# Six-stage decoder on one core: each stage prepares the next stage's normalised, turned rows itself

## The chip, the cores and the metric

One NeuronCore of a Trainium2 chip runs the whole program. The metric is the device time of one execution in microseconds (us); less is better.

## The reference, cut to what matters

`x` is 4 sequences of 1024 rows of 512 float32 values. Six sublayers follow each other, and every one adds its result to `x` and begins with the same layer norm:

```
x = x + window_attention(layernorm(x))         # 16 heads, keys within 16 rows
x = x + block_attention(layernorm(x), ctx)     # 16 heads, own and previous block of 128 keys
x = x + expert_ffn(layernorm(x))               # top 2 of 8 experts of rank 16
x = x + band_attention(layernorm(x))           # one head of 512, keys within 128 rows
x = x + cross_attention(layernorm(x), ctx)     # 16 heads of 64, all 1024 keys
x = x + fp8_ffn(layernorm(x))                  # rows rounded to fp8, one 512x512 matrix
layernorm(x) = (x - mean) / sqrt(var + 1e-5)   # per row of 512
```

## The kernel before, in words

A stage is one function. It works through the 4 sequences b = 0..3, and a sequence is 8 tiles of 128 rows (t = 0..7). Between stages the rows live in DRAM (`x_after_...`). Tile names begin with the stage: `wa_`, `ba_`, `ef_`, `bd_`, `ca_`, `ff_`. Products are made of two float16 parts, high and low (`TERMS`, three matmuls for one).

A stage needs its normalised rows as `n.xt[0]`, `n.xt[1]`: features on the partitions, rows along the free dimension, high and low part. For the first sequence an **opening block** (`open_sublayer`) makes them while nothing else of the stage can run: SP loads 8 tiles of rows (L302), DVE takes moments (`norm_stats` L145, `norm_aggregate`), POOL the inverse root, DVE writes the normalised rows (L167), PE turns them with four 128x128 float32 transposes per tile (`norm_flip` L200), ACT writes the high part (L209), DVE the low part (L215). The same block loads and splits the stage's weights (L330, L351). Then comes a second block, the main one. All engines meet in a barrier between blocks. For sequences 1 to 3 the same norm is made inside the main block, between the attention steps of the sequence before (rows by POOL in window, block and band attention, by DVE in the other two); in cross attention the turning is a DMA (`dma_start_transpose` from `ca_xh` to `ca_xt`, L1655). In window, block, expert and band stages sequences 0 to 2 are a hardware loop (`sequences`) and sequence 3 stands behind it.

The end of a sequence in window, block and expert stage is the **out projection**: PE makes tile t in one of four banks (L392; it waits for the residual add of tile t - 3), DVE adds it to the residual rows in `ring` (L403), SP stores the rows (`stream_rows` L250) and loads the next sequence's rows into the same slot. In the band stage the tiles go through one pipeline. PE: `score(t+1)`, `flip(t)`, `weigh(t-1)`. DVE: `residual(t-1)` L1453, `maxima(t+1)` (L1440 to L1447), reciprocal of t, low part of the turned probabilities of t (L1480). ACT: exponential of t (L1415), high part of t (L1420). The last tile of a sequence ends with `residual(7)`. Cross attention goes in 64 steps per sequence, two heads of a row tile each, with the projections of later heads put beside fixed steps. It turns its probabilities by DMA (`ca_pt`, L1663), two per step, all issued by SP. Its weights (`ca_w`) are split on POOL in the expert stage's main block (L1060 to L1072), and its own `wo` in its opening block.

Queues are in program order on each engine: a DMA stands in SP's queue behind every wait that SP's program puts before it.

## Time and profile before

| | |
|---|---|
| median of 3 runs | 3933.62 us (3915.23 to 3938.9) |
| the profiled execution | 3928.19 us |
| its span | 3926.5 us, mean granted TensorE clock 0.920 |
| busy over the span | PE 3189.5 us (81%), DVE 2749.5 (70%), ACT 2315.5 (59%), POOL 886.3 (23%) |
| DMA queue of SP | 496.65 MB, 57.6% of 16 engines |

The six stages lie one after another in the span: window attention from 0 to 758.7, block attention to 1325.6, expert stage to 1534.1, band attention to 1954.6, cross attention to 3741.8, fp8 stage to the end. Each of these times is the end of the last residual add of a stage. The span starts with the first instruction; the profiled execution's own time is 1.7 us more.

### The profile page before, as it was taken

The numbers are of one execution on the slowest core, as the hardware profiler recorded it, in microseconds if no ns is written. First come the engines' busy times: TensorE is split into PE (matmuls) and PEld (weight loads), VectorE is DVE, ScalarE is ACT, GpSimd is POOL, SyncE is SP. The second block draws the span as 40 slices with busy tenths as digits, with TensorE's granted clock in tenths as the row PEclk, the third lists the DMA queues.
The fourth block names the chain that finished last, engine by engine and source line by source line (L and its number), as shares of the span: only waits on it lengthen the run. The fifth ranks groups of instructions, "written<-read, shape, count | busy, mean of one in ns | idle before, by whom it ended". The sixth has DMA issues, their size and how long they took to land. (4 is left out here: it accounts for less than half of the span.)

```text
span 3926.5 us, 80363 instructions
## 1 busy us (share of the span) xinstructions
PE 3189.5 (81%) x31035; PEld 1891.3 (48%) x31184; DVE 2749.5 (70%) x3971; ACT 2315.5 (59%) x4346; POOL 886.3 (23%) x1462
## 2 busy tenths in 40 slices
PE   6999999788999644999868887888798879988734
PEld 3646465555566432444444554455445444555411
DVE  4737364676697466344268996798778987898678
ACT  3727364485686212233257886688767876788534
POOL 2212120053331042222012232222312232222122
PEclk9999999889999776999979999999999999999966
DMA  3020110223121355122169999999999999999843
GB/s 110 2 66 21 47 45 1 100 109 131 51 83 45 111 198 178 67 71 73 38 168 207 186 188 182 216 188 189 193 203 195 188 199 179 196 191 192 163 142 128
DMA packets 1198676, 514.39 MB, mean 131 GB/s; under 512 B 1102548, under 2 KB 1103572, under 8 KB 1196248
## 3 DMA queue, kind: packets, MB, share of 16 engines
q1 hardware_dynamic: 1195080, 496.65, 57.6%
q0 software_dynamic: 3216, 12.58, 0.9%
q8 instruction: 250, 4.10, 0.4%
q14 instruction: 130, 1.06, 0.1%
HBM read 169.38 MB, written 65.01 MB: 60 GB/s over the span
## 5 line engine op out<-in xcount | busy, mean ns | idle before, releaser
L1913 DVE SCALAR_TENSOR_TENSOR ca_halves<-ca_probs,ca_inv,ca_halves 128x1024 f16<-128x1024 f32 x512 | 654.6, 1278 | 168.3 <-ACT ca_halves L1842 163.3
L1842 ACT ACTIVATE ca_halves<-ca_probs,ca_inv 128x1024 f16<-128x1024 f32 x512 | 585.7, 1144 | 159.7 <-DMA ca_pt<-ca_halves 156.4
L1907 DVE TENSOR_REDUCE ca_neg_max<-banks 128x1 f32<-128x1024 f32 x512 | 622.6, 1216 | 68.6 <-PE banks L1727 68.1
L1834 ACT ACTIVATE ca_probs<-banks,ca_neg_max 128x1024 f32<-128x1024 f32 x512 | 567.8, 1109 | 107.0 <-DVE ca_neg_max L1907 104.6
L1727 PE MATMUL banks<-ca_kt,ca_qt 64*128 64x512 f16 x3072 | 388.1, 387 | 133.5 <-ACT ca_probs L1834 127.5
L1747 PE MATMUL banks<-ca_pt,ca_v 128*64 128x256 f16 x6144 | 390.9, 278 | 8.8 <-DMA ca_pt<-ca_halves 7.9
L1747 PEld LDWEIGHTS banks<-ca_pt,ca_v 128*64 128x64 f16 x6144 | 320.9, 111 | 114.4 <-issue 99.1
L1688 POOL TENSOR_SCALAR ca_inv<-ca_total 128x1 f32<-128x1 f32 x512 | 99.5, 194 | 1182.6 <-ACT ca_probs L1834 1180.6
L1727 PEld LDWEIGHTS banks<-ca_kt,ca_qt 64*128 64x128 f16 x3072 | 134.4, 95 | 326.6 <-issue 126.2
L1691 POOL TENSOR_TENSOR ca_inv<-ca_inv,ca_minus_one 128x1 f32<-128x1 f32 x512 | 281.0, 549 | 42.6
L596 ACT ACTIVATE ba_probs<-banks,ba_neg_max 128x256 f32<-128x256 f32 (+1 forms) x512 | 194.0, 475 | 88.5 <-DVE ba_neg_max L618 87.2
L1716 PE MATMUL banks<-ca_w,ca_ct 128*128 128x128 f16 x3072 | 196.4, 228 | 58.5 <-issue 37.5
L1716 PEld LDWEIGHTS banks<-ca_w,ca_ct 128*128 128x128 f16 x3072 | 186.2, 102 | 79.0 <-issue 74.0
L1708 PE MATMUL banks<-ca_xt,ca_w 128*128 128x512 f16 x768 | 193.0, 405 | 36.5 <-issue 19.4
L1708 PE MATMUL banks<-ca_ct,ca_w 128*128 128x512 f16 x768 | 179.5, 384 | 26.4 <-DVE ca_kt L1895 24.1
L596 ACT ACTIVATE wa_probs<-banks,wa_neg_max 128x128 f32<-128x128 f32 x704 | 191.3, 399 | 14.7 <-DVE wa_neg_max L618 14.6
L1783 PE MATMUL banks<-ca_wo,ca_ot 128*128 128x512 f16 x768 | 171.2, 379 | 10.2 <-DVE ca_ring L1901 5.3
L643 DVE TENSOR_TENSOR ba_pt<-banks,ba_pt 128x512 f16<-128x512 f32 x240 | 154.5, 682 | 17.7 <-ACT ba_pt L609 17.4
L618 DVE TENSOR_REDUCE ba_neg_max<-banks 128x4 f32<-128x1024 f32 (+1 forms) x128 | 146.6, 1146 | 24.2 <-PE banks L510 24.2
L529 PE MATMUL banks<-ident,ba_probs 128*128 128x128 f32 x960 | 138.8, 286 | 7.3 <-DVE ba_pt L643 4.0
L609 ACT ACTIVATE ba_pt<-banks 128x512 f16<-128x512 f32 x240 | 133.8, 622 | 18.4 <-PE banks L529 17.6
L1708 PEld LDWEIGHTS banks<-ca_xt,ca_w 128*128 128x128 f16 x768 | 73.9, 103 | 146.0 <-issue 55.5
(317 smaller groups left out, 5635.5 us busy)
## 6 DMA issues: line engine op xcount, KB each, us to landing
ca_w<-ca_w_parts SPq DMA_DIRECT2D x32, 768.0 KB, 5.5
wa_x<-in_x SPq DMA_DIRECT2D x32, 256.0 KB, 5.3
wa_ring<-in_x SPq DMA_DIRECT2D x32, 256.0 KB, 2.9
x_after_window_attention<-wa_ring SPq DMA_DIRECT2D x32, 256.0 KB, 2.0
ba_x<-x_after_window_attention SPq DMA_DIRECT2D x32, 256.0 KB, 5.2
ba_kt_stage<-in_ctx_t SPq DMA_DIRECT2D x4, 2048.0 KB, 8.0
ba_v_stage<-in_ctx SPq DMA_DIRECT2D x4, 2048.0 KB, 14.0
ba_ring<-x_after_window_attention SPq DMA_DIRECT2D x32, 256.0 KB, 2.9
```

The source lines that it names most:

```text
L596: act.activation(self.probs[:, u % 2, j, g, k0:], self.psum[:, 2 * (u % 2) + j, g * width + k0:(g + 1) * width], ACT.Exp, bias=self.neg_ma ...
L643: dve.tensor_tensor(lo, self.bank(group, f), hi, ALU.subtract).then_inc(self.flip_lo, 1)
L1691: pool.tensor_tensor(inv[:, at], inv[:, at], minus_one[:, :], ALU.pow).then_inc(inverted, 1)
L1708: last = pe.matmul(psum[:, bank, :], w[:, turn % 2, m, p, k, :], src[q][:, k, cols], start=(j == 0), stop=(j == 3 * KC - 1))
L1716: last = pe.matmul(psum[:, bank, cols], ct[p][:, k, t * P:(t + 1) * P], w[:, turn % 2, 2, q, k, :], start=(j == 0), stop=(j == 3 * KC - 1))
L1727: last = pe.matmul(psum[:, 2 * ((2 * step + h) % SLOTS) + half, :], qt[a][p][r, t * P:(t + 1) * P], kt[a][q][r, half * HALF:(half + 1) * H ...
L1747: last = pe.matmul(psum[r, OUT_BANK, 0:2 * P], v[turn % 2][q][:, kb, r], pt[:, first:first + 2, h, NT * p + kb, :], start=(kb == 0 and (p, ...
L1783: last = pe.matmul(psum[:, SPARE, :], ot[p][:, k, t * P:(t + 1) * P], wo[q][:, k, :], start=(j == 0), stop=(j == 3 * PAIRS - 1))
L1834: act.activation(probs[:, slot, :], scores(i), ACT.Exp, bias=neg_max[:, slot:slot + 1], accum_out=total[:, slot:slot + 1]).then_inc(exped, 1)
L1842: act.activation(halves[:, slot, 0, :], probs[:, slot, :], ACT.Copy, scale=inv[:, slot:slot + 1]).then_inc(split_hi, 1)
L1907: dve.tensor_reduce(out=neg_max[:, slot:slot + 1], in_=scores(i), axis=X_AXIS, op=ALU.max, negate=True).then_inc(maxed, 1)
L1913: dve.scalar_tensor_tensor(out=halves[:, slot, 1, :], in0=probs[:, slot, :], scalar=inv[:, slot:slot + 1], in1=halves[:, slot, 0, :], op0= ...
```

## The change

The opening blocks of the block, expert, band and cross stages are gone, and so is the norm inside their main blocks. Window attention and the fp8 stage still make their norm themselves (class `Norm`); the other four have only residual rows (`Residual`) and receive tokens (`Arrivals`) from DRAM tensors `ba_tokens`, `ef_tokens`, `bd_tokens`, `ca_tokens`, float16, both parts, 256 KB per tile in two runs of 1 KB per partition.

- The stage before writes them (class `Tokens`). Once the residual add of tile t is done, DVE takes the moments, POOL the inverse root (window stage: times the query scale), DVE writes the normalised rows, ACT the high and POOL the low half, SP turns both halves with one transposing DMA of 128x1024 float16 and stores the result with a second DMA. Rows, halves and turned tiles have two slots each. A transposing DMA waits until the store of the tile two before has landed.
- Weights of the block, expert and band stages are loaded and split at the start of their main blocks; the block stage starts with two tiles of context. In the band stage the V projection comes before the merging of the query and key weights. The bias of V is added to the residual rows by POOL, where one matmul per tile had added it.
- The splitting of the cross stage's weights moves from POOL in the expert stage to POOL in the band stage, in pieces of 512 columns, and now includes `wo`.
- The cross stage's residual ring has 8 slots, not 4.
- The expert stage projects sequence b + 1 between the turning of b and its out projection, with two banks for the projection.
- The hardware loops are gone: all four sequences are written out.

The diff, cut to its core:

```diff
+def tokens_moments(dve, k, b, t):
+    i = NT * b + t
+    dve.wait_ge(k.n.res_ready, i + 1)
+    dve.bn_stats(k.stats[:, t, :], k.n.ring[:, t, :]).then_inc(k.measured, 1)
+    dve.wait_ge(k.measured, i + 1)
+    dve.memset(k.fence[:, :], 0.0)
+    dve.bn_aggr(k.mv[:, t, :], k.stats[:, t, :]).then_inc(k.moments, 1)
+def tokens_rstd(pool, k, b, t):
...
+    pool.wait_ge(k.moments, i + 1)
+    pool.tensor_tensor(rstd, k.mv[:, t, 1:2], consts.eps[:, 0:1], ALU.add).then_inc(k.eps_added, 1)
...
+        pool.tensor_tensor(rstd, rstd, consts.minus_half[:, 0:1], ALU.pow).then_inc(k.rstd_ready, 1)
+def tokens_rows(dve, k, b, t):
+    i = NT * b + t
+    dve.wait_ge(k.rstd_ready, i + 1)
+    if i >= 2:
+        dve.wait_ge(k.high, i - 1)
+        dve.wait_ge(k.low, i - 1)
+    dve.tensor_scalar(k.rows[:, t % 2, :], k.n.ring[:, t, :], k.mv[:, t, 0:1], k.rstd[:, t:t + 1],
+                      ALU.subtract, ALU.mult).then_inc(k.made, 1)
+def tokens_high(act, k, b, t):
+    act.wait_ge(k.made, i + 1)
+    if i >= 2:
+        act.wait_ge(k.turn_done[t % 2], 16 * (i // 2))
+    act.activation(k.halves[:, t % 2, 0, :], k.rows[:, t % 2, :], ACT.Copy).then_inc(k.high, 1)
+def tokens_low(pool, k, b, t):
+    pool.wait_ge(k.high, NT * b + t + 1)
+    pool.tensor_tensor(k.halves[:, t % 2, 1, :], k.rows[:, t % 2, :], k.halves[:, t % 2, 0, :],
+                       ALU.subtract).then_inc(k.low, 1)
+def tokens_turn(sp, k, b, t):
+    sp.wait_ge(k.high, i + 1)
+    sp.wait_ge(k.low, i + 1)
+    if i >= 2:
+        sp.wait_ge(k.kept[t % 2], 16 * (i // 2))
+    sp.dma_start_transpose(k.turned[:, t % 2, :, :], k.halves[:, t % 2, :, :].rearrange("p q d -> p (q d)")
+                           ).then_inc(k.turn_done[t % 2], 16)
+def tokens_keep(sp, k, b, t):
+    sp.wait_ge(k.turn_done[t % 2], 16 * ((NT * b + t) // 2 + 1))
+    sp.dma_start(k.kept_in[b * P:(b + 1) * P, :, t, :],
+                 k.turned[:, t % 2, :, :].rearrange("p (q k) c -> p q (k c)", q=2)).then_inc(k.kept[t % 2], 16)

 def stream_rows ... def sequence(b, follows):
+        for t in range(NT + 2):
             if t < NT:
+                if beside is not None:
+                    beside(b, t, follows)
+                sp.wait_ge(n.res_ready, NT * b + t + 1)
+                sp.dma_start(tokens_in(x_out, b, t), n.ring[:, t, :]).then_inc(n.stored[t], 16)
+            if 1 <= t <= NT:
+                tokens_turn(sp, k, b, t - 1)
+            if t >= 2:
+                tokens_keep(sp, k, b, t - 2)
+                sp.wait_ge(n.stored[t - 2], 16 * b + 16 * (n.turn + 1))
+                if follows:
+                    sp.wait_ge(k.made, NT * b + t - 1)
+                    load_residual(sp, n, x_in, b + 1, t - 2)

+def out_projection_vector(dve, n, o, k, b):
     for t in range(NT):
+        residual_add(dve, n, o, b, t)
+        tokens_moments(dve, k, b, t)
+        if t >= 1:
+            tokens_rows(dve, k, b, t - 1)

 window, block (act):   local.scalar(act, b, ...)
+                    for t in range(NT if not ahead else NT - 1):
+                        tokens_high(act, k, b, t)

 band (act), behind the high part of the turned probabilities of t:
-                        if ahead:
-                            norm_high(act, n, b + 1, t, NORM_BANKS[t % 2])
+                        if t >= 2:
+                            tokens_high(act, k, b, t - 2)
 band (dve), between maxima(b, t + 1) and the reciprocal of t:
+                        if t >= 1:
+                            tokens_moments(dve, k, b, t - 1)
+                        if t >= 2:
+                            tokens_rows(dve, k, b, t - 2)
 band (pe):
-                        pe.matmul(bank, consts.ones[:, 0:P], bv[:, :],
-                                  start=False, stop=True).then_inc(projected, 1)
 band (pool), per sequence:
+                    load_wide(b)
+                    for t in range(NT):
+                        pool.tensor_tensor(rows, rows, bv[:, :], ALU.add).then_inc(biased, 1)
+                    for i in range(5):
+                        split_wide(b, i)
+                    for t in range(NT):
+                        tokens_rstd(pool, k, b, t)
+                        if t >= 1:
+                            tokens_low(pool, k, b, t - 1)
+                        if t in (1, 3, 5):
+                            split_wide(b, 5 + t // 2)
+                    store_wide(b)
+                    tokens_low(pool, k, b, NT - 1)
 expert (pe):
+                    if follows:
+                        project(b + 1)
+                    pe.wait_ge(flip_lo, FLIPS * (b + 1))
 cross (sp), at the end of a sequence (context, then tokens; two tiles a step):
+                    if b + 1 < B and BATCH - 10 <= s < BATCH - 6:
+                        for t in range(2 * (s - (BATCH - 10)), 2 * (s - (BATCH - 10)) + 2):
+                            a.load(sp, b + 1, t)
 def sequences(engine, body):
-    with engine.Fori(0, B - 1) as b:
-        body(b, True)
-    body(B - 1, False)
+    for b in range(B):
+        body(b, b + 1 < B)
```

## Rows read from the trace of the kernel before

**Rows 1.** Windows of joins and cross attention: busy PE, PEld, DVE, ACT, POOL, clock, DMA share

```profile
758.70:796.40 37.70, 8.54 (x32) 6.00 (x34) 17.20 (x34) 9.83 (x16) 6.55 (x9) 0.56 0.69 245
1325.50:1362.00 36.50, 8.66 (x32) 5.86 (x32) 16.52 (x37) 5.93 (x11) 2.02 (x4) 0.56 0.39 137
1534.10:1587.60 53.50, 23.43 (x188) 13.71 (x188) 25.98 (x47) 13.23 (x18) 3.87 (x8) 0.65 0.54 189
1954.60:1988.60 34.00, 8.56 (x33) 5.91 (x34) 19.50 (x35) 8.15 (x10) 1.96 (x3) 0.54 0.65 239
2600.00:2700.00 100.00, 81.04 (x868) 49.46 (x867) 91.35 (x102) 80.16 (x118) 25.64 (x66) 0.98 1.04 189
```

**Rows 2.** Timeline of the band stage, one tile of sequence 3, without its norm

```profile
1929.37 0.75 DVE L1453 SCALAR_TENSOR_TENSOR bd_ring<-banks,bd_total,bd_ring 128x512 f32<-128x512 f32 x1 [2.83 <-PE banks L1370]
...
1931.08 0.54 DVE L1480 TENSOR_TENSOR bd_pt<-banks,bd_pt 128x384 f16<-128x384 f32 x1
1931.13 0.58 ACT L1415 ACTIVATE bd_probs<-banks,bd_shift 128x384 f32<-128x384 f32 x1 [3.28 <-DVE bd_shift L1447]
...
1932.24 2.10 PE L1370 MATMUL banks<-bd_v,bd_pt 128*128 128x512 f16 x9
...
1934.45 0.75 DVE L1453 SCALAR_TENSOR_TENSOR bd_ring<-banks,bd_total,bd_ring 128x512 f32<-128x512 f32 x1 [2.83 <-PE banks L1370]
```

**Rows 3.** Costliest groups: POOL's power of one column, mean ns

```profile
L1691 POOL TENSOR_TENSOR ca_inv<-ca_inv,ca_minus_one 128x1 f32<-128x1 f32 x512 | 281.0, 549 | 42.6
```

**Rows 4.** Instructions of tile ca_xh, ns min/median/max

```profile
L1655 SPq DMA_TRANSPOSE ca_xt<-ca_xh x48: 1189/1260/2015, 2335.6 to 3268.5; - x48
L1880 ACT ACTIVATE ca_xh<-ca_xn x24: 612/627/631, 2327.2 to 3255.2; 128x512 f16<-128x512 f32 x24
L1698 POOL TENSOR_TENSOR ca_xh<-ca_xn,ca_xh x24: 1152/1362/2031, 2327.9 to 3255.9; 128x512 f16<-128x512 f32 x24
```

**Rows 5.** DMA issues: KB of each, median us from issue to landing

```profile
ca_w<-ca_w_parts SPq DMA_DIRECT2D x32, 768.0 KB, 5.5
...
x_after_window_attention<-wa_ring SPq DMA_DIRECT2D x32, 256.0 KB, 2.0
...
ca_pt<-ca_halves SPq DMA_TRANSPOSE x512, 4.6
...
ca_xt<-ca_xh SPq DMA_TRANSPOSE x48, 2.7
```

**Rows 6.** Timeline of SP's queue at the first join: start, us, DMA

```profile
761.86 1.30 SPq L302 DMA_DIRECT2D ba_x<-x_after_window_attention  x3
```

**Rows 7.** Timeline of DVE in the expert stage: the first gate

```profile
1377.54 0.18 DVE L1158 TENSOR_REDUCE ef_top<-ef_gh 128x8 f32<-128x64 f32 x1
```

**Rows 8.** Timeline of DVE in block attention: first maxima and first add, sequences 1, 3

```profile
938.32 1.29 DVE L618 TENSOR_REDUCE ba_neg_max<-banks 128x4 f32<-128x512 f32 x2 [2.40 <-PE banks L510]
...
1052.37 0.69 DVE L403 SCALAR_TENSOR_TENSOR ba_ring<-banks,ba_ring 128x512 f32<-128x512 f32 x1 [5.39 <-PE banks L392]
...
1205.97 0.69 DVE L618 TENSOR_REDUCE ba_neg_max<-banks 128x4 f32<-128x512 f32 x1 [0.18 <-PE banks L510]
...
1306.73 0.69 DVE L403 SCALAR_TENSOR_TENSOR ba_ring<-banks,ba_ring 128x512 f32<-128x512 f32 x1 [4.60 <-PE banks L392]
```

**Rows 9.** Timeline of PE: the bias matmul of a V tile

```profile
1590.32 0.39 PE L1303 MATMUL banks<-bd_bv,ones 33*128 33x512 f16 x1
```

**Rows 10.** Timeline of DVE in cross attention: first residual add of sequences 1, 2, 3

```profile
2857.11 0.69 DVE L1901 SCALAR_TENSOR_TENSOR ca_ring<-banks,ca_ring 128x512 f32<-128x512 f32 x1 [0.55 <-PE banks L1783]
...
3292.97 0.69 DVE L1901 SCALAR_TENSOR_TENSOR ca_ring<-banks,ca_ring 128x512 f32<-128x512 f32 x1 [1.52 <-PE banks L1783]
...
3693.11 0.69 DVE L1901 SCALAR_TENSOR_TENSOR ca_ring<-banks,ca_ring 128x512 f32<-128x512 f32 x1 [0.55 <-PE banks L1783]
```

**Rows 11.** Instructions of tile ef_xn, ns min/median/max

```profile
L167 DVE TENSOR_SCALAR ef_xn<-ef_x,ef_mv,ef_rstd x32: 533/546/3218, 1347.3 to 1506.8; 128x512 f32<-128x512 f32 x32
```

**Rows 12.** Timeline of POOL in the expert stage: splitting of the cross stage's weights

```profile
1444.29 3.65 POOL L1066 TENSOR_SCALAR ef_cw<-ef_cw 128x4096 f32<-128x4096 f32 x1
```

More of the change, by code:

```diff
@@ L124, in __init__, with tile, tiles, load @@
         self.xt_hi, self.xt_lo = sem(f"{tag}_xt_hi"), sem(f"{tag}_xt_lo")
-        self.res_ready = sem(f"{tag}_res_ready")
-    def residual_rows(self, engine, b, t):
-        slot, turns = t % self.slots, NT // self.slots
-        engine.wait_ge(self.ring_loaded[slot], 16 * turns * b + 16 * (t // self.slots + 1))
-        return self.ring[:, slot, :]
+class Arrivals:
+    def __init__(self, sb, sem, tag, source, slots=1):
+        self.source = source.rearrange("r (q t c) -> r q t c", q=2, t=NT)
+        self.slots = slots
+        self.xt = sb(f"{tag}_xt", [P, slots, 2, NT, KC, P], F16)
+        self.loaded = [[sem(f"{tag}_xt_loaded{s}_{t}") for t in range(NT)] for s in range(slots)]
+    def tile(self, p, b, t):
+        return self.xt[:, b % self.slots, p, t, :, :]
+    def tiles(self, p, b, first, last):
+        return self.xt[:, b % self.slots, p, first:last, :, :]
+    def load(self, sp, b, t):
+        sp.dma_start(self.xt[:, b % self.slots, :, t, :, :].rearrange("p q k c -> p q (k c)"),
+                     self.source[b * P:(b + 1) * P, :, t, :]).then_inc(self.loaded[b % self.slots][t], 16)
+    def wait(self, engine, b, t):
+        engine.wait_ge(self.loaded[b % self.slots][t], 16 * (b // self.slots + 1))
@@ new lines, with __init__ @@
+class Tokens:
+    def __init__(self, sb, sem, tag, n, kept_in, scale=None):
+        self.n, self.scale = n, scale
+        self.kept_in = kept_in.rearrange("r (q t c) -> r q t c", q=2, t=NT)
+        self.stats, self.mv = sb(f"{tag}_tok_stats", [P, NT, 6], F32), sb(f"{tag}_tok_mv", [P, NT, 2], F32)
+        self.rstd, self.fence = sb(f"{tag}_tok_rstd", [P, NT], F32), sb(f"{tag}_tok_fence", [P, 1], F32)
+        self.rows = sb(f"{tag}_tok_rows", [P, 2, D], F32)
+        self.halves = sb(f"{tag}_tok_halves", [P, 2, 2, D], F16)
+        self.turned = sb(f"{tag}_tok_turned", [P, 2, 2 * KC, P], F16)
+        self.measured, self.moments = sem(f"{tag}_tok_measured"), sem(f"{tag}_tok_moments")
+        self.eps_added, self.powered = sem(f"{tag}_tok_eps_added"), sem(f"{tag}_tok_powered")
+        self.rstd_ready, self.made = sem(f"{tag}_tok_rstd_ready"), sem(f"{tag}_tok_made")
+        self.high, self.low = sem(f"{tag}_tok_high"), sem(f"{tag}_tok_low")
+        self.turn_done = [sem(f"{tag}_tok_turned{i}") for i in range(2)]
+        self.kept = [sem(f"{tag}_tok_kept{i}") for i in range(2)]
@@ L274, in stream_rows @@
     sequences(sp, sequence)
+    for slot in range(2):
+        sp.wait_ge(k.kept[slot], 16 * (B * NT // 2))
 def open_sublayer(nc, tag, n, x_in, jobs, biases=(), also_load=None):
@@ L979, in sequence @@
                             next_context(b, t)
+                    for t in range(NT if not ahead else NT - 1):
+                        tokens_high(act, k, b, t)
+                act.wait_ge(ctx_begun, 32)
+                for t in range(EARLY):
+                    split_high(act, t)
                 act.wait_ge(ctx_loaded, 32)
-                for t in range(NT):
+                for t in range(EARLY, NT):
                     split_high(act, t)
@@ L1045, in _, with before_stores @@
             def _(sp):
-                stream_rows(sp, n, x_in, x_out)
+                sp.dma_start(wga_stage[:, :, 0:E], view(dram["l0_g"])).then_inc(w_loaded, 16)
+                sp.dma_start(wga_stage[:, :, E:GA], view(dram["l0_a"])).then_inc(w_loaded, 16)
+                sp.dma_start(wb_stage[:, :, :], view(dram["l0_b"])).then_inc(w_loaded, 16)
+                for t in range(NT):
+                    a.load(sp, 0, t)
+                for t in range(NT):
+                    a.load(sp, 1, t)
+                for t in range(NT):
+                    load_residual(sp, n, x_in, 0, t)
+                def before_stores(b, follows):
+                    if b + 2 < B:
+                        sp.wait_ge(projected, NT * (b + 1))
+                        for t in range(NT):
+                            a.load(sp, b + 2, t)
+                stream_rows(sp, n, x_in, x_out, k, before=before_stores)
             @block.gpsimd
```

696 lines of the change are left out of this document (371 added, 325 removed).

## The prediction

> **What bounds the kernel now.** I read the windows view over the whole span first, then the timeline of each engine at the joins, the DMA issues last. No engine bounds the whole: PE is 81% busy, and what ends last changes with the stage. The reader should see three things. At the joins from one stage to the next the work stands nearly still [rows 1]: between the last residual add of a stage and the first main matmul of the next lie 37.7, 36.5, 53.5 and 34.0 us, in which PE is busy for 8.5, 8.7, 23.4 and 8.6. In cross attention, 45% of the span, DVE is 91% busy, PE 81, ACT 80 and the DMA engines full (share 1.04). In band attention the tile goes round one chain of waits, every 5.08 us [rows 2]. Call T the start of a stage's last residual add (0.7 us before its end); from T the joins are 38.4, 37.2, 54.2 and 34.7.
>
> **The new chain behind a tile.** After its residual add a tile needs: moments on DVE, 0.9 (0.7 as in `norm_stats`, rest estimated), the root on POOL, about 1.0 (0.55 [rows 3] and a short add), rows on DVE 0.55, high half 0.63, low half 1.36, the transposing DMA, the store. A 512-column transposing DMA holds SP 1.26 and lands after 2.7, one of 2048 columns lands after 4.6 [rows 4, 5]; 1024 columns are put between, at 3.3. The store is priced by the rows' store, 2.0 [rows 5]. The last tile alone takes 0.7 + 0.9 + 1.0 + 0.55 + 0.63 + 1.36 + 3.3 + 2.3 = 10.7 us from T.
>
> But tiles queue. In SP's program the transposing DMA of tile i - 1 is followed by the store of turned tile i - 2, and the next transposing DMA waits until that store has landed. So the chain's pace is at least 1.26 + 2.0 = 3.3 us a tile. If the store can't land before the transposing DMA issued ahead of it, it is 3.3 + 1.5 = 4.8. I take 3.8, nearer to the lower end, because the rows' store, the same 256 KB, is the nearest row, and add something for the residual store and load of every tile in the same queue. PE makes out tiles every 2.6 us, so the chain falls behind: its first transposing DMA is issued at R0 + 6.7 (R0 the first add), its eighth 7 x 3.8 later, at R0 + 33.3. T is R0 + 18.1, and the stage ends at T + 15.2 + 3.3 + 2.3 = T + 20.8. The barrier to the next block costs 1.2 (in the old kernel T + 0.7 + 2.0, first load at T + 3.9 [rows 5, 6]), so the next stage's first load is issued at T + 22.
>
> **The joins.** Window to block: 1.3 MB land in about 6.5 (768 KB take 5.5 [rows 5]), then one split on ACT and two on POOL, 3.1: first matmul at T + 31.6 for 38.4: -7. Without the lag it is -17. Block to expert: small weights 4.5 and their splits 2.6, first matmul at T + 29 for 37.2, and the first gate, at T + 52.7 [rows 7] in the old kernel, no longer waits for the second sequence's rows to be loaded and measured, some 7 more: -15. Expert to band: T + 22.5, one matrix of 1 MB 5.5, splits 1.9 and 2.3, a bubble of 1.3 before the merge: 33.5 for 38.6 (54.2 without the merge's 15.6, which stays): -5. Band to cross: tiles come slowly there, no lag; the end is POOL's last store of split weights, T + 12.4, barrier, then 2.8 MB in about 11: 24.6 for 34.7: -10. Together -37.
>
> **Window attention.** Its norm stays. Between sequences ACT comes late by up to 5 us for the projections, but PE has eight banks there and needs no evacuation for 10 us: 0. If the chain is slower than 4, this cover is gone.
>
> **Block attention.** From first maxima to first residual add sequence 1 takes 114.0 and sequence 3, which makes no norm and no next context, 100.8 [rows 8]. DVE is the chain of a step, and the norm's low halves (8 x 0.6) and moments (8 x 0.7) are in it; the context's splits are ACT's and stay, 3. So the norm goes with -10 in each of three sequences: -30. The loop's way back: sequence 1's first maxima came after 2.40 us idle, sequence 3's, which follows without a branch, after 0.18 [rows 8]: -2 twice, -4. The Trainium skill's page "Runtime: NRT & Kernel Launch", section "Instruction fetch mechanics", says that a taken branch breaks the sequential prefetch and stalls; by that rule this row would be the price of each of the loops, and the trace agrees here. Against it: ACT must write the high halves of tiles 0 to 6 before its first exponential, and the seventh waits for the fifth's transposing DMA, R0 + 6.7 + 4 x 3.8 + 3.3 + 0.6 = T + 7.7 where the first exponential had started some 4 after T: +3.7 x 3 = +11. Sum -23.
>
> **Expert stage.** From the first gate to the end of the last add it takes 156.6 [rows 1, 7]. New: gate 6.1; then PE turns and projects the next sequence before the out projection, first add at gate + 14.9; 7 tiles of DVE work at 2.4 (add 0.7, moments 0.9, rows 0.55, waits) 16.8; the tail of the moments 2.3; ACT late with exponential and turned halves 2.5: 36.5 x 3, and 27.6 for the last: 137. -19. The slow weight splitting on POOL, behind which the old norm stood, is gone from here.
>
> **Band attention.** 32 bias matmuls of 0.39, overlapping a little, 0.35 each, in a PE-bound phase [rows 9]: -11. PE's norm transposes are worth nothing: sequence 3, without them, has the same pace. The new orders cost: from `residual(t-1)` (time 0) DVE has made the shift and ACT starts the exponential of t + 1 at 1.76 [rows 2]. Now ACT's program puts the high half of tile t - 2 before that exponential; it waits for rows t - 2, which DVE makes only after the moments of t - 1: 1.64 + 0.9 + 0.55, ACT starts at 3.1, the exponential at 3.7, 1.95 later. Everything behind (flip, weigh, next residual) moves with it: 5.08 becomes 7.0. It strikes t = 2 to 6, so 5 x 1.95, and 0.3 and 1.4 for tiles 1 and 7 by the low part's start [rows 2]: +11.5 a sequence, +46. Weights, biases and splitting on POOL hide below the 40 us of projections. Sum +35.
>
> **Cross attention.** First adds lie 435.9 and 400.1 us apart [rows 10]. Of the 35.8 the last sequence also lacks six projections, 6 x 2.6; some 20 are the norm's: rows, stats, 8 x 1.3 on a DVE that is 91% busy, 8 x 0.63 on ACT, 2 MB of loads and 16 transposing DMAs on full DMA engines. Not all of it is on the path; I take 13. The new loads of tokens, 2 MB, come together with 2 MB of context at steps 54 to 57, where step 56 is already the slowest: +4. -9 (bounds -19 and 0) x 3 = -27.
>
> **Sum.** -37 - 23 - 19 + 35 - 27 = -71. The profiled execution took 3928.2, so 3857; the median of the runs is 5 higher. I predict 3859.
>
> **Rivals.** (a) The chain is hidden: if the store lands in 1.3, its pace is PE's 2.6. The joins end at T + 10.7 (3 x -10), ACT isn't late (-11, -3): 3815. For it: the lower bound, 3.3, is not far. Against: 2.0 is the shortest landing of the rows. (b) The band's wait is smaller because ACT or DVE gets ahead: -46 at most: 3813. Against: both orders are fixed in the program. (c) The other side, slower: the chain's DMAs follow one another, transposing 3.3, then store, residual store and residual load about 1 each, pace 6.2. Each us of pace costs 7 in three joins, 4 in three sequences of window, block and expert stage, 57 in all. From 5.1 on the change gains nothing; at 6.2 it is +137: 3996. For it: in cross attention the rows' queue is full. Against: here a tile has 2.6 us of its own. (d) DVE's rows are held up by POOL. The same instruction took 0.55 in the median and 3.22 beside POOL's 3.65 [rows 11, 12]. Now each of 128 such rows stands beside POOL's low halves of 1.36: in the expert stage up to 32 x 1.36, half of it 22; in the band chain, beside the root, 20 x 0.7; and the rest in pace: +50, 3910. The Trainium skill's page "SBUF — State Buffer", section "Who interferes with whom", states that whoever of the two issues first keeps the shared port pair for the whole instruction; this rule speaks against the change, the trace agrees with it, and by it alone the case is (d).
>
> **How the numbers follow.** Mine 0.43, (a) 0.22, (b) 0.10, (c) 0.12, (d) 0.13. The range reaches to (a) with cross attention at its better bound, 3785, and above (d) to 3930; (c) and the sum of (a) and (b) stay out. A measurement of this kernel can tell about 1% (39 us) from no change. Mine, (a) and (b) are faster by more than that, less 0.03 for mine missing it: 0.72. (d) and the near part of the others 0.16; (c) 0.12.
>
> **What would show it.** Right: in the band stage residual adds 7.0 apart, ACT's idle before its high half ended by DVE; transposing DMAs of the window stage 3.8 apart at its end and no opening block; in block attention 104 from first maxima to first add. Wrong: band tiles still 5.1 apart (b); transposing DMAs 2.6 apart (a) or over 5 (c); rows on DVE over 1 us (d). Cross attention is the largest unknown: if the token loads hold up step 56, its 27 vanish.

## The result, and the profile after

The changed kernel takes 3908.9 us (median of 17 runs) where the kernel before takes 3924.3 (17 runs on the same chip): ratio 0.9958, interval 0.9945 to 0.9972. That is 15 us gained; the forecast, 3859 us, was 69 below the profiled execution of the kernel before. Its profiled execution has a span of 3907.1 us, 19.4 less than before. One of the six runs of e11_all below was in a slower state of the chip (granted clock 0.88) and is left out of its figures. The stages, each from last residual add to last residual add (read in DVE's timeline), tell where the forecast failed:

```
stage      before    after   change  forecast
window      758.0    756.7     -1.3      0
block       566.9    589.4    +22.5    -30   (join -7, steps -23)
expert      208.5    182.0    -26.5    -34   (join -15, rest -19)
band        420.4    459.1    +38.7    +30   (join -5, V bias -11, orders +46)
cross      1787.3   1735.1    -52.2    -37   (join -10, rest -27)
```

One stage, block attention, is 52.5 us off. The other four are within 16 each. Cross attention alone gave 15.2 more than forecast, as much as the whole gain: with it as forecast, the change would have won nothing.

First the joins, windows of the kernel after from the end of a stage's last residual add to the next stage's first main matmul (columns as in [rows 1]), and the same stretch of cross attention:

```profile
757.40:790.40 33.00, 0.00 (x0) 0.03 (x1) 1.96 (x5) 4.08 (x7) 9.71 (x17) 0.55 0.67 199
1346.84:1375.10 28.26, 0.00 (x0) 0.00 (x0) 3.21 (x7) 3.06 (x5) 4.63 (x8) 0.58 0.60 174
1528.82:1561.30 32.48, 0.00 (x1) 0.03 (x1) 4.26 (x6) 3.80 (x4) 6.29 (x12) 0.50 0.66 193
1987.91:2017.73 29.82, 0.00 (x0) 0.03 (x1) 2.85 (x6) 1.26 (x2) 4.53 (x7) 0.50 0.71 242
...
2600.00:2700.00 100.00, 83.11 (x880) 50.40 (x878) 87.52 (x87) 80.67 (x119) 24.39 (x66) 0.97 1.07 189
```

The joins shrank by 4.7, 8.2, 21.0 (of which 15.6 is the merge, now behind the V projection) and 4.2, and PE does nothing at all in them. From T, the start of the last add, the first matmuls come 33.7, 29.0, 33.2 and 30.5 later; forecast were 31.6, 29, 33.5 and 24.6.

SP's queue at the end of the window stage (start, us, DMA) shows the new chain:

```profile
756.62 1.26 SPq L253 DMA_TRANSPOSE wa_tok_turned<-wa_tok_halves  x1
757.94 0.59 SPq L260 DMA_DIRECT2D ba_tokens<-wa_tok_turned  x1
758.62 0.56 SPq L380 DMA_DIRECT2D x_after_window_attention<-wa_ring  x1
760.73 1.25 SPq L253 DMA_TRANSPOSE wa_tok_turned<-wa_tok_halves  x1
...
772.89 1.23 SPq L253 DMA_TRANSPOSE wa_tok_turned<-wa_tok_halves  x1
774.17 2.35 SPq L260 DMA_DIRECT2D ba_tokens<-wa_tok_turned  x2
779.80 0.58 SPq L160 DMA_DIRECT2D ba_xt<-ba_tokens  x1
```

Five transposing DMAs lie between 756.62 and 772.89: a pace of 4.07 us (forecast 3.8). The store lands after 2.8 us (the page's median); the transposing DMA of the tile two later waits for that. The block's first load comes at T + 23.1 (forecast T + 22).

The band tile, timelines of DVE and ACT in sequence 4, to be held against [rows 2]:

```profile
1959.13 0.75 DVE L1694 SCALAR_TENSOR_TENSOR bd_ring<-banks,bd_total,bd_ring 128x512 f32<-128x512 f32 x1 [3.38 <-PE banks L1597]
...
1960.77 0.68 DVE L190 BATCH_NORM_STATS2 bd_tok_stats<-bd_ring 128x6 f32<-128x512 f32 x1
...
1961.60 0.55 DVE L217 TENSOR_SCALAR bd_tok_rows<-bd_ring,bd_tok_mv,bd_tok_rstd 128x512 f32<-128x512 f32 x1
...
1962.13 0.54 DVE L1747 TENSOR_TENSOR bd_pt<-banks,bd_pt 128x384 f16<-128x384 f32 x1
...
1962.18 0.63 ACT L227 ACTIVATE bd_tok_halves<-bd_tok_rows 128x512 f16<-128x512 f32 x1 [4.60 <-DVE bd_tok_rows L217]
1962.72 0.56 ACT L1657 ACTIVATE bd_probs<-banks,bd_shift 128x384 f32<-128x384 f32 x1
...
1966.05 0.75 DVE L1694 SCALAR_TENSOR_TENSOR bd_ring<-banks,bd_total,bd_ring 128x512 f32<-128x512 f32 x1 [3.38 <-PE banks L1597]
```

ACT waits 4.60 us for the rows, and the exponential starts 3.59 after the residual add instead of 1.76. The next add comes 6.92 after the last one (forecast 7.0).

In block attention, ACT at the start and in the middle of sequence 2, and DVE's maxima there:

```profile
935.39 0.63 ACT L227 ACTIVATE ba_tok_halves<-ba_tok_rows 128x512 f16<-128x512 f32 x1 [3.35 <-DMA ba_tok_turned<-ba_tok_halves]
935.93 2.15 ACT L722 ACTIVATE ba_probs<-banks,ba_neg_max 128x128 f32<-128x128 f32 x8
...
967.54 0.60 ACT L735 ACTIVATE ba_ot<-banks 128x512 f16<-128x512 f32 x1 [0.43 <-PE banks L664]
974.53 0.63 ACT L1035 ACTIVATE ba_kt<-ba_kt_stage 128x512 f16<-128x512 f32 x1 [6.39 <-DMA ba_v_stage<-in_ctx]
...
968.96 1.22 DVE L743 TENSOR_REDUCE ba_neg_max<-banks 128x4 f32<-128x1024 f32 x1
979.65 1.23 DVE L743 TENSOR_REDUCE ba_neg_max<-banks 128x4 f32<-128x1024 f32 x1 [0.30 <-PE banks L636]
```

Two waits stand in these rows. The first was forecast: the exponentials begin 6.6 after T (929.38; forecast 7.7) because high half 6 waits for a transposing DMA. The second was not: ACT stands still for 6.39 us until the next context has landed. SP's queue says why:

```profile
948.53 0.52 SPq L260 DMA_DIRECT2D ef_tokens<-ba_tok_turned  x1
949.14 0.56 SPq L364 DMA_DIRECT2D ba_ring<-x_after_window_attention  x1
949.76 0.94 SPq L1049 DMA_DIRECT2D ctx_part<-ba_kt  x2
959.47 0.38 SPq L1007 DMA_DIRECT2D ba_kt_stage<-in_ctx_t  x1
```

The store of the split context stands behind the last tile of the chain, at T + 20.4, and the load of the next context waits for that store. Each sequence has 32 maxima and 8 adds on DVE. The next table cuts it into pieces by the starts of some of them (m0, m2, m11, m13 and m31: the first, third, twelfth, fourteenth and last maxima; R0 and R7: the first and last add), in us:

```
            R7-m0  m0-m2  m2-m11  m11-m13  m13-m31  m31-R0  R0-R7   sum
before  1    39.9    6.5    30.0      6.2     58.5    18.1   18.1  177.2
        2     3.1    3.6    27.9      6.2     58.5    17.8   18.6  135.7
        3     3.2    3.0    28.5      6.2     58.5    16.6   18.1  134.2
        4     0.9    3.0    22.4      6.2     52.5    16.6   18.1  119.8
after   1    35.5   13.5    25.0      7.1     55.0    18.2   18.3  172.7
        2     2.0    7.5    26.7     14.0     56.8    18.1   18.1  143.2
        3     2.0    8.5    26.1     13.0     57.1    18.2   18.2  143.1
        4     2.0    8.4    26.0      6.1     52.5    17.0   18.2  130.4
```

The norm did leave (m13-m31: 58.5 before, 55.0, 56.8 and 57.1 after), but 22 us came in at m0-m2 and 15 at m11-m13.

### The profile page after: what moved, and what is told of

It is laid out like the page before. It is cut to its first block and busy times, and to the rows that moved or that the text cites. A ratio compares the mean times of both kernels' runs of the same rounds, so it can differ in the third digit from the quotient of the medians.

```text
span 3907.1 us, 77141 instructions
## 1 busy us (share of the span) xinstructions
PE 3115.2 (80%) x30736; PEld 1828.7 (47%) x30736; DVE 2732.7 (70%) x4021; ACT 2313.1 (59%) x4341; POOL 1073.2 (27%) x1851
## 5 line engine op out<-in xcount | busy, mean ns | idle before, releaser
L1948 PE MATMUL banks<-ca_w,ca_ct 128*128 128x128 f16 x3072 | 187.8, 222 | 41.4 <-issue 26.0
L1940 PE MATMUL banks<-ca_xt,ca_w 128*128 128x512 f16 x768 | 186.6, 395 | 26.1 <-issue 11.7
L1948 PEld LDWEIGHTS banks<-ca_w,ca_ct 128*128 128x128 f16 x3072 | 177.8, 100 | 62.4 <-issue 60.4
L1940 PEld LDWEIGHTS banks<-ca_ct,ca_w 128*128 128x128 f16 x768 | 71.8, 100 | 177.4 <-issue 72.3
L630 PE MATMUL banks<-ba_mask,ident_b 128*128 128x512 bf16 x256 | 84.2, 413 | 84.5 <-ACT ba_probs L722 50.7
```

The source lines that it names most:

```text
L1940: last = pe.matmul(psum[:, bank, :], w[:, turn % 2, m, p, k, :], source, start=(j == 0), stop=(j == 3 * KC - 1))
L1948: last = pe.matmul(psum[:, bank, cols], ct[p][:, k, t * P:(t + 1) * P], w[:, turn % 2, 2, q, k, :], start=(j == 0), stop=(j == 3 * KC - 1))
```

## The experiments

All are edits of the changed kernel; whole times are given as ratio to the kernel before, to be held against the 0.9958 of the change itself. Where nothing was edited, stages still differ from run to run: the window stage lies between 755.7 and 762.4 us, an unedited block stage between 587.3 and 596.0, band stage between 459.1 and 467.1, cross attention between 1727.4 and 1744.3. Edits worth less than that are judged by their own pieces of the table. Where nothing is edited these repeat to about 1 us, except m2-m11 and what follows it: in sequences 2 to 4 of the runs with an unchanged start m2-m11 takes either 24 to 27 us or 30 to 32. PE's granted clock goes with it: 0.82 to 0.92 in the first case, 0.65 to 0.71 in the second. In e1, which doesn't touch this stage, both stand side by side, m2 to m11 of sequences 2 to 4:

```profile
938.64:970.37 31.73, 30.21 (x331) 20.34 (x332) 22.93 (x41) 21.00 (x52) 11.02 (x9) 0.71 0.84 268
1079.49:1104.22 24.73, 24.13 (x332) 17.13 (x333) 21.86 (x41) 20.88 (x52) 11.01 (x9) 0.92 0.79 267
1221.89:1253.63 31.74, 30.24 (x331) 20.34 (x332) 23.02 (x41) 21.00 (x52) 10.98 (x9) 0.71 0.50 157
```

In sequences 2 and 3 a slow m2-m11 is followed by a short m11-m13 (31.7 and 7.6 in e1, where 26.7 and 14.0 stand above), for the context lands in the meantime: slow steps hide the wait for it. So a short m11-m13 shows a cured stall only behind a fast m2-m11.

**e1_band_behind and e8_band_act_only.** Both orders of the band stage, and ACT's alone.

```diff
 band (act), behind the high part of the turned probabilities of t:
-                        if t >= 2:
-                            tokens_high(act, k, b, t - 2)
+                        if t >= 3:
+                            tokens_high(act, k, b, t - 3)
 band (dve), e1 only: these move from before the reciprocal of t to behind the low part of t
                         if t >= 1:
                             tokens_moments(dve, k, b, t - 1)
                         if t >= 2:
                             tokens_rows(dve, k, b, t - 2)
```

> Band stage: DVE's moments and rows stand behind the low part of the turned probabilities, ACT's high half is that of tile t - 3. Theory (the order of the two programs holds up the exponential): residual adds of sequences 2 to 4 come 5.1 to 5.4 us apart instead of 7.0, the stage shrinks from 459 to 411 +- 6 us, the whole by 45 to 50. Rival (the new work is simply too much for DVE, ACT or DMA): the adds stay above 6.5 apart and the whole gains under 12.

> Band stage: only ACT's half of band_behind; DVE still makes moments and rows ahead of the low part of the turned probabilities. Theory (both orders cost, one after the other: ACT's holds the exponential, DVE's the low part that the weighing waits for): adds 5.9 to 6.2 us apart, the stage 25 to 33 shorter than 459. Rival A (it is all ACT's order, as the prediction had it): 5.1 apart, 60 shorter. Rival B (all DVE's): 6.7 or more apart, under 12 shorter.

e1: 3844.2 us, ratio 0.9811 (0.9781 to 0.9841); band stage 396.3 instead of 459.1; adds 5.11 apart. e8: 3877.3, ratio 0.9880 (0.9863 to 0.9896); stage 434.9, adds 5.85 apart. ACT in e1:

```profile
1904.29 0.58 ACT L1657 ACTIVATE bd_probs<-banks,bd_shift 128x384 f32<-128x384 f32 x1 [2.66 <-DVE bd_shift L1687]
...
1905.60 0.49 ACT L1662 ACTIVATE bd_pt<-banks 128x384 f16<-128x384 f32 x1 [0.64 <-PE banks L1587]
1906.11 0.63 ACT L227 ACTIVATE bd_tok_halves<-bd_tok_rows 128x512 f16<-128x512 f32 x1
```

The high half has no wait any more, the exponential starts 1.76 after its residual add (1902.53). So none of the new work is too much for an engine; the two orders were the whole price: 24.2 us of the stage went with ACT's, another 38.6 with DVE's on top (DVE's alone was not run). The prediction had seen ACT's only. The stage gains 63 instead of the expected 48. Part of the surplus is clock: some tiles of the kernel after ran at a lower one. Windows of the kernel after, one tile from residual add to residual add each:

```profile
1738.71:1747.29 8.58, 6.48 (x40) 3.33 (x38) 3.40 (x11) 1.68 (x4) 4.50 (x6) 0.80 0.35 64
1747.29:1754.21 6.92, 4.86 (x40) 2.89 (x38) 3.40 (x11) 1.68 (x4) 2.15 (x3) 1.00 0.34 97
```

Same instructions on PE, DVE and ACT, but PE's clock is granted at 0.80 in the first, part of it at 1.2 GHz. The nine weighing matmuls take 3.77 us there and 2.11 at 2.4 GHz. PE had waited 2.1 us for the exponential in both tiles, so the wait alone doesn't tell why the first was struck. In the same sequence the tile before last (8.72, clock 0.67) and the last (5.50, 0.50) ran slowly too. In e1 no two adds of a sequence lie more than 5.12 apart, but for one pair at 6.21.

**e2_four_turned.** The store that the chain waits for.

```diff
-        self.turned = sb(f"{tag}_tok_turned", [P, 2, 2 * KC, P], F16)
+        self.turned = sb(f"{tag}_tok_turned", [P, TS, 2 * KC, P], F16)      # TS = 4
 tokens_turn:
-    if i >= 2:
-        sp.wait_ge(k.kept[t % 2], 16 * (i // 2))
+    if i >= TS:
+        sp.wait_ge(k.kept[t % TS], 16 * (i // TS))
```

> Four slots instead of two for the turned tiles, so a transposing DMA waits for the store of the tile four before. Theory (that wait sets the chain's pace of 4.08 us a tile, and the lag behind PE is what delays the joins and ACT at the start of a sequence): transposing DMAs come 2.6 to 3.0 apart, the last one of the window stage is issued 8 us after the last residual add instead of 16; joins of window, block and expert stage 7 to 9 shorter each; block attention's time from first to third maxima falls from 8.4 to 5; the whole 30 to 45 us less. Rival (the DMA engines or SP's issue time set the pace): 3.8 or more apart and under 8 us gained.

3866.1 us, ratio 0.9855 (0.9839 to 0.9872), span 3865.0: 42 less. SP at the end of the window stage:

```profile
757.97 1.31 SPq L256 DMA_TRANSPOSE wa_tok_turned<-wa_tok_halves  x1
...
760.88 1.32 SPq L256 DMA_TRANSPOSE wa_tok_turned<-wa_tok_halves  x1
...
763.64 1.32 SPq L256 DMA_TRANSPOSE wa_tok_turned<-wa_tok_halves  x1
...
767.58 2.35 SPq L263 DMA_DIRECT2D ba_tokens<-wa_tok_turned  x2
773.20 0.58 SPq L160 DMA_DIRECT2D ba_xt<-ba_tokens  x1
```

The pace is 2.8, the next stage's first load comes 15.2 after T (758.0) instead of 23.1. Block stage 576.6 (-12.8), expert 165.5 (-16.5), band 452.1 (-7.0): 36 of the 42 lie in these three. That is rival (a), made by an edit, as far as it goes: (a) had it worth 44 with a pace of 2.6 everywhere. But 2.8 holds only for the last sequence of a stage. In the first three, where SP also issues the residual loads, most transposing DMAs come 3.1 to 3.8 apart, and most land later (after 3.6 to 4.7 us, where 2.7 to 3.5 was usual). By the prediction's prices, 7 per us and join and 4 per us and sequence, the two gains in pace (1.3 in three joins, some 0.6 in nine sequences) would be worth about 49. Block attention's first steps hardly moved (m0-m2 6.6 to 7.5 in sequences 2 to 4), which the expectation missed. ACT still waits there for a transposing DMA, in sequence 2 until T + 5.1 (T is 921.82) instead of T + 6.0:

```profile
926.91 0.63 ACT L230 ACTIVATE ba_tok_halves<-ba_tok_rows 128x512 f16<-128x512 f32 x1 [3.01 <-DMA ba_tok_turned<-ba_tok_halves]
```

**e3_context_early and e7_context_by_tile.** Two ways to the stall at the twelfth maxima.

```diff
 e3, block (sp), before the stores of sequence b:
-                    keep_context(b)
-                    if follows:
-                        load_context(sp, b + 1, range(NT), ctx_loaded)
+                    if b == 0:
+                        keep_and_load(0)
+                    if follows:
...
+                        keep_and_load(b + 1)
 e7: the store stays, the load of b + 2 goes tile by tile between the token loads
+                            if b + 2 < B and t >= 3:
+                                load_tile(b + 2, t - 3)
 e7 (act), next_context (ctx_tile: a semaphore for each tile of context):
-                        act.wait_ge(ctx_loaded, 32 * (b + 2))
+                    act.wait_ge(ctx_tile[t], 32 * (b + 1))
```

> Block attention: SP stores and loads the context ahead of a sequence's residual stores, not behind them and the turning of the eighth tile. Theory (ACT's split of the next context waits for a load that stands behind the new chain in SP's queue): the two maxima steps after the eleventh take 6.2 to 7.0 us in sequences 2 and 3 instead of 14.0 and 13.0, the stage is 13 to 15 shorter. Rival (the 6 MB delay the chain's DMAs as much as they gain): the stall at the eleventh goes, but the first steps or the last adds get as much longer, under 4 us in all.

> Block attention: the context after the next is loaded tile by tile while the attention steps run, as its staging comes free, and ACT waits for each tile by itself; nothing large is in flight beside the chain. Theory (the stall at the eleventh step is the load's place in SP's queue, and context_early lost its gain because 6 MB stood ahead of the transposing DMAs): both stalls go, eleventh to thirteenth maxima 6 to 7.5 in sequences 2 and 3, first to last add of a sequence 18, the stage 12 to 15 shorter. Rival (the store of the split context, 2 MB that still stands behind the chain, is what ACT waits for): the stall shrinks by 2 to 5 us only, the stage by under 8.

e3: 3917.8 us, ratio 0.9988 (0.9978 to 0.9998), slower than the change itself. The stall is gone (m11-m13 7.3 and 7.1, the second behind an m2-m11 of 26.9), but R0-R7 of sequences 1 and 2 is 26.9 and 26.1 instead of 18.3 and 18.1: the block stage takes 599.6. In sequence 1:

```profile
914.93 0.92 SPq L1007 DMA_DIRECT2D ba_kt_stage<-in_ctx_t  x1
915.88 1.39 SPq L1009 DMA_DIRECT2D ba_v_stage<-in_ctx  x1
917.32 6.79 SPq L380 DMA_DIRECT2D x_after_block_attention<-ba_ring  x2
924.23 6.20 SPq L253 DMA_TRANSPOSE ba_tok_turned<-ba_tok_halves  x1
...
935.11 0.63 ACT L227 ACTIVATE ba_tok_halves<-ba_tok_rows 128x512 f16<-128x512 f32 x1 [13.03 <-DMA ba_tok_turned<-ba_tok_halves]
...
937.78 1.37 DVE L217 TENSOR_SCALAR ba_tok_rows<-ba_ring,ba_tok_mv,ba_tok_rstd 128x512 f32<-128x512 f32 x1 [9.02 <-POOL ba_tok_rstd L203]
```

With 6 MB of context in flight (2 stored, 4 loaded) the issue of the chain's DMA takes 6.20 us on SP and its landing up to 10.8, where the median is 2.9; the two-slot chain hands that on to ACT (13.03) and to the residual adds. The Trainium skill, "DMA: Bandwidth & Descriptors", section "Queues, rings and completion order", says that each DMA engine consumes a queue's descriptors in ring order; the row agrees.

e7: 3905.0 us, ratio 0.9943 (0.9922 to 0.9963). m11-m13 is 7.3 and 7.3, R0-R7 unharmed (18.1, 18.3), the stage 580.4: 9 shorter than after and 7 than the shortest unedited one, not 12 to 15. But m2-m11 was of the slow kind in both sequences (31.8 and 30.4), and behind such steps unedited runs have 7.3 to 8.5 as well. This run alone therefore doesn't show the stall gone; e9 and e11 do. Windows in sequence 2, kernel of e7:

```profile
936.00:942.00 6.00, 2.68 (x19) 1.59 (x20) 0.69 (x1) 2.69 (x9) 1.35 (x2) 0.50 1.20 204
942.00:948.00 6.00, 4.58 (x47) 2.48 (x46) 3.06 (x7) 3.78 (x11) 3.29 (x3) 0.78 0.71 218
948.00:954.00 6.00, 6.00 (x54) 3.40 (x54) 4.18 (x8) 3.62 (x9) 5.21 (x5) 0.50 0.79 219
954.00:960.00 6.00, 6.00 (x47) 3.89 (x44) 3.64 (x7) 3.15 (x8) 2.53 (x2) 0.50 0.92 354
```

PE had waited 6.2 us at the start of the sequence and ran at 1.2 GHz behind it. The clock came back in part (0.78), PE waited another 1.4 us, and from 948 to 960 it ran at 1.2 GHz again though 100% busy, in steps of 3.6 to 4.5 us. With an unchanged start 13 of 27 sequences (2 to 4 of nine runs) had such slow steps; what decides between the two, no run settled.

**e6_high_spread.** ACT's late start.

```diff
 block (act):
-                        if b >= 1 and step == 0:
-                            tokens_high(act, k, b - 1, NT - 1)
+                        if b >= 1 and step in (0, 1, 3):
+                            tokens_high(act, k, b - 1, {0: NT - 3, 1: NT - 2, 3: NT - 1}[step])
 block (dve): tokens_rows of tile 7 behind step 2, not 0
```

> Block attention: ACT writes the high halves of tiles 5, 6 and 7 behind the next sequence's steps 0, 1 and 3, DVE the rows of tile 7 behind step 2. Theory (ACT's first exponentials stand behind high halves that wait for the slow chain): first to third maxima 3 to 4 us instead of 7.5 to 8.5, third to twelfth 24 to 27; the stage is 12 to 18 shorter. Rival (the wait moves along: the steps behind which the high halves now stand are held as long): first to twelfth maxima stays at 34 to 35 and the stage moves by under 5.

3905.4 us, ratio 0.9942 (0.9925 to 0.9959). m0-m2 is 3.5, 3.0 and 3.0 instead of 7.5 to 8.5; sequence 4 falls from 130.4 to 122.9. PE's wait at the start of these sequences falls from 6 or 7 us to 2.2 to 2.4. But in sequences 2 and 3 m11-m13 grows to 20.4 and 20.2: what the start won is waited for at the context, in ACT's timeline

```profile
976.94 0.63 ACT L1035 ACTIVATE ba_kt<-ba_kt_stage 128x512 f16<-128x512 f32 x1 [12.97 <-DMA ba_v_stage<-in_ctx]
```

Stage 582.3: half the theory, in one sequence of three. The two stalls stand one behind the other.

**e9_block_both.** e6 and e7 together.

> high_spread and context_by_tile together. Theory (the two stalls follow one another, so the time that the spreading won at the first steps was only waited away for the context at the twelfth): sequences 2 and 3 take 127 to 131 from last add to last add instead of 143, sequence 4 123; block attention 548 to 556 instead of 589, the whole 33 to 41 less. Rival (another wait, the store of the split context or SP's order, takes their place): sequences 2 and 3 stay above 136, the stage above 570.

3886.3 us, ratio 0.9907 (0.9887 to 0.9927). Sequences 2 to 4 take 129.9, 131.9 and 122.9, the stage 558.4. m11-m13 is 7.4 and 9.0, where e6 alone had 20.4 and 20.2: here the stall is shown gone. The two edits alone gave 7.1 and 9.0, together 31.0. Two things had hidden what they are worth: e6's gain was waited away for the context, and e7 had the slow steps in two sequences. With the high halves spread these are absent: m2-m11 was 23.4 to 26.8 in all nine such sequences (2 to 4 of e6, e9 and e11). The stage is 2 above the expected range, sequence 3 by 1; the whole gained 22, not 33 to 41; in the profiled run cross attention and the window stage, unedited, took 9 and 3 more.

**e10_first_splits.** The start of sequence 1.

```diff
 block (act), behind(step):
+                        if b == 0 and step < NT - EARLY:
+                            split_high(act, EARLY + step)
 block (act), ahead of the sequences:
-                for t in range(EARLY, NT):
-                    split_high(act, t)
```

> Block attention: ACT splits tiles 2 to 7 of the first context behind steps 0 to 5 of sequence 1, not ahead of its first exponential. Theory (the two-tile start is given back, since the first exponential waits for the landing and splitting of the other six tiles): first to third maxima 5 to 8 instead of 13.5, third to twelfth 26 to 30 instead of 24 to 25, the stage 4 to 8 shorter. Rival (ACT has no room in these steps, or POOL's low halves hold the third tile): first to twelfth stays at 37 or more.

3918.1 us, ratio 0.9991 (0.9977 to 1.0006). m0-m2 falls from 13.5 to 3.8, m0-m11 from 38.5 to 33.1, as the theory had it. The time comes back at m11-m13 (18.8 instead of 7.1), again ACT at the context, for 11.42 us. Sequence 1 is 7.4 longer and the stage takes 602.9, where 4 to 8 less than 589.4 were expected; the other 6 lie in later sequences, with the slow steps in two of them. So it is the same stall in a third sequence, and alone the edit is a loss.

**e4_tokens_later and e5_context_together.** In cross attention PE waits three times, 7.6 to 8.3 us, for the context of the next sequence before it projects K. The kernel before has no such wait for a DMA.

```diff
 cross (sp), both:
-                    if b + 1 < B and BATCH - 10 <= s < BATCH - 6:        # tokens
+                    if b + 1 < B and BATCH - 8 <= s < BATCH - 4:
 e5 only:
-                    if b + 1 < B and s in (BATCH - 10, BATCH - 9):       # context, a half each
+                    if b + 1 < B and s == BATCH - 10:                    # both halves
```

> Cross attention: the loads of the next sequence's tokens come at steps 56 to 59 instead of 54 to 57, behind those of the context. Theory (2 MB of tokens and 2 MB of context side by side delay the context that K waits for, 8.0, 7.6 and 8.3 us in three sequences): that wait falls below 2 us each and the stage is 18 to 24 shorter. Rival (the context is late for another reason, or Q then waits for the tokens instead): a wait of 5 or more stays before the same projections and the stage moves by under 6.

> Cross attention: both halves of the next context are loaded at step 54, as in the kernel before, and the tokens at steps 56 to 59. Theory (K at step 56 waits for the second half because it is loaded a step later, at 55): the waits of 7.6 to 8.3 us before K fall below 1 us, and the stage gets 10 to 18 shorter. Rival (that wait of PE costs nothing, since DVE, ACT and the DMA queue are behind anyway at these steps): the wait goes or shrinks, but the first residual adds stay 416 to 420 us apart and the stage moves by under 5.

e4: ratio 0.9973 (0.9959 to 0.9987); the three waits shrink to 6.1, 6.7 and 6.4, cross attention takes 1735.1 as before the edit. e5: 0.9947 (0.9930 to 0.9964), 1732.6. PE at the same place in the kernel after and in e5:

```profile
2385.53 4.34 PE L1940 MATMUL banks<-ca_ct,ca_w 128*128 128x512 f16 x12 [7.98 <-DMA ca_ct<-ctx_part]
```

```profile
2380.66 2.75 PE L1941 MATMUL banks<-ca_ct,ca_w 128*128 128x512 f16 x12 [0.40 <-DMA ca_ct<-ctx_part]
```

The wait is gone and nothing is won: the first adds stay 415.7, 421.7 and 402.1 apart (after: 416.5, 425.8, 400.4). PE waits for ACT's exponentials instead, a few us on:

```profile
2387.70 2.74 PE L1960 MATMUL banks<-ca_kt,ca_qt 64*128 64x512 f16 x12 [4.29 <-ACT ca_probs L2070]
```

The kernel before has such waits for ACT too, 8.1, 7.5 and 6.5 us, some 57 us ahead of the first adds (in e5 it is 46 to 49). So PE is ahead of ACT there anyway; what holds ACT was not tried. The rival held both times. The longest single waits of PE in the steps of cross attention were worth nothing.

**e11_all.** e1, e2, e6, e7, e10 and e5 together.

> All six edits that moved a wait: band_behind, four_turned, high_spread, context_by_tile, first_splits, and both context halves of the cross stage at step 54. Theory (the stalls are separate and add up): band stage 390, block attention 530 to 545, expert 163 to 168, window 757, cross 1725 to 1733, fp8 180: 3750 to 3775 in all, 4% less than the kernel before. Rival (with one stall gone the next one behind it decides): above 3795.

3774.2 us (median of five), ratio 0.9625 (0.9606 to 0.9644), 1 inside the expected range. Stages: window 758.7, block 535.3, expert 165.6, band 394.8, cross 1738.3 (5 above what was expected). Block attention's sequences take 156.6, 128.9, 127.0 and 122.9, and the first start of e10 now pays (m0-m2 3.8, m11-m13 6.9). This version beats the kernel before by some 150 us and the changed kernel by some 135.

## Why the prediction was right or wrong, point by point

**Block attention, -30, measured +22.5: the step that failed.** From first maxima to first add sequences 1 to 3 take 118.9, 123.1 and 122.9 us, where 104 was named as the sign of being right. Its parts:

- "Window to block ... first matmul at T + 31.6: -7". The first maxima come 4.4 earlier, and the next ones then wait 7.0 longer for the other six tiles of context, which ACT splits ahead of its first exponential. The forecast ended at the first matmul, and put this second wait at nothing: it is 9.6 off. e10 removed the wait, e11 the loss behind it.
- "The norm goes with -10 in each of three sequences". Without stalls (e11) m2-m11 and m13-m31 are 7.1 and 7.8 shorter in sequences 2 and 3, and 8.5 in sequence 1 of the kernel after: -23, not -30.
- "ACT late +11". The mechanism is right (e6), and so is the size of the delay: the first exponentials of sequences 2 to 4 come 2.7, 3.6 and 5.8 later behind the last add, 12 in all. The steps lose more by it, 14.8 at m0-m2 and, by e6, another 1.5 to 2.7 per sequence at m2-m11, where PE's granted clock is 0.82 to 0.90 instead of 0.89 to 1.00.
- Left out: the context. The prediction named what the chain does to the residual loads and to ACT's high halves, but not the store and the load of the context that stand behind it in SP's queue; the wait for them was put at nothing without a reason. It cost 14.6 at m11-m13 and 3.9 behind it. Beside e7, spreading the high halves is worth 22 us; alone it gave 7.
- "The loop's way back, -4": sequences 2 and 3 start 1.1 and 1.2 earlier behind the last add, sequence 4 1.1 later: -1.2. So the 2.40 us in [rows 8] was not, for the most part, the price of the branch; the prediction had put it down to what the Trainium skill ("Runtime: NRT & Kernel Launch", "Instruction fetch mechanics") says of taken branches. What the rest of it was, no run tells.

**Band orders, +46, measured +56 between first and last adds** (192.9 us in four sequences for 136.5)**.** The chain of ACT's high half, DVE's rows and the exponential is as foretold, 6.92 for 7.0. Mis-sized in two ways: tiles at both ends run at a lower granted clock (8.58, 8.72 and 5.50, unpriced), and e8 and e1 show that DVE's order had a price of its own. The V bias, forecast -11 or 2.8 a sequence, fits: last add to next first add fell by 3.2, 3.6 and 4.2, together 11.0. No run took the bias alone, and the hardware loop's end went from the same stretch.

**The chain, 3.8 us a tile.** Right in kind and nearly in size (4.07); e2 shows that the wait for the store set it. In window attention a pace over 4 was said to uncover ACT's lateness; the stage stayed the same (-1.3). Rival (c), over 5, did not happen. By the prediction's price of pace e2 would have gained some 49 us; it gained 36 to 42.

**Expert stage, -34, measured -26.5.** Join as forecast (T + 29.0), and so is the first gate, at T + 37.9, 14.8 earlier. Behind it 11.8 were gained for 19: the time from the second gate to the third is 42.9 us for 36.5, from the last to the end 31.4 for 27.6 (DVE's timeline). With e2's faster chain these are 37.9 and 29.3.

**Cross attention, -37, measured -52.** The join gave 4.2 of 10: the first matmul comes at T + 30.5 for 24.6. The steps gave 48 where 27 was taken: 20 up to the first adds of sequence 1, then 18.2, 10.1 and nothing. I had taken 13 of 20 for the norm. Two of three gains are as large as if it had been all 20, but no run took the norm alone, and the ring of 8 slots came with it. The +4 for the token loads is not seen: to move them by two steps changed nothing (e4).

**Rival (d), rows on DVE held by POOL.** It had 3910 us, and 3909 was measured, but that is chance. Instructions of the tiles of rows, ns min/median/max:

```profile
L217 DVE TENSOR_SCALAR ef_tok_rows<-ef_ring,ef_tok_mv,ef_tok_rstd x32: 515/547/1368, 1403.4 to 1534.2; 128x512 f32<-128x512 f32 x32
```

```profile
L217 DVE TENSOR_SCALAR bd_tok_rows<-bd_ring,bd_tok_mv,bd_tok_rstd x32: 515/546/1470, 1641.1 to 1990.1; 128x512 f32<-128x512 f32 x32
```

By the means of these groups (656 and 631 ns for a median of 547 and 546) both stages lose 3 us each, where (d) took 50 in all. The Trainium skill ("SBUF — State Buffer", "Who interferes with whom") says that, where DVE uses the ports that it shares with POOL, the engine that comes second is blocked for the whole instruction of the other. The longest rows, 1368 and 1470 ns, fit that beside POOL's low halves of 1152 to 1156, but few of the rows are so long.

**The number itself.** The sum gave 3857, and with the 5 us named beside it 3862; 3859 was put down. The difference changes nothing.

## What to carry to other kernels

When work is added to a queue, list everything that the queue issues behind it and when each is needed; the one that is needed last may be the price. A wait found in a profile is worth its length only if nothing waits behind it: try it with the next one removed too (7 and 9 us alone, 31 together). Some waits are worth nothing (three of 8 us of PE in cross attention). In a pipeline with fixed orders put a step for the next stage behind the instruction that the loop waits for, and let it work on a tile for which all inputs have long been there: 63 us for moving a few lines.

## What was not expected of the hardware

A stall of PE can cost more than its length. In e7, after 6.2 us of waiting, the granted clock was 0.50 from 936 to 942 us; it was 0.78 in the next 6, and after another 1.4 us of waiting 0.50 from 948 to 960, with PE 100% busy in those twelve. The Trainium skill ("TensorE: Matmul & The Clock Gate", "HAM oscillation — how this bites in real kernels") says of a PE that waits for DMAs that it is throttled again and starts the next burst cold. The rows agree for a wait for ACT, and they show that the slow stretch can last longer than the stall. Over all runs, sequences 2 to 4: behind waits of 5.2 us and more nine steps had 0.65 to 0.71 in 13 of 27 cases and took some 5 us more; behind the waits of 2.2 to 2.7 that e6's edit leaves, in none of nine. The length of the wait alone doesn't decide: in sequence 1, with the splits ahead as in the kernel after, PE waits 10 us at this place, and the clock of the same steps never was below 0.82.

In e3 a transposing DMA of 256 KB, which lands after 2.9 us in the median, took up to 10.8, and SP needed 6.20 us to issue one, with 6 MB of plain DMAs ahead of it in the same queue.
